# GpSimd and ScalarE order behind the mixing: residual roots, low parts of the weights, and two normalisings

## The chip, the cores and the metric

One Trainium2 chip, 8 cores. Every core runs the same program on other data: core c owns one tile of 128 tokens of one of the two sequences, and computes what its tile needs of the whole sequence. The cores do not talk to each other. The metric is the device time of the slowest core, in microseconds (us), as the median of several runs.

## The reference

Two layers, each an attention-like part and a feed-forward part, with a layernorm in front of each part and one on its result, and a residual sum:

```python
x = x + ln(mix(ln(x)))     # mix: weight * blockmask(32x32), 512 -> 512
x = x + ln(ffn0(ln(x)))    # silu(h Wg + bg) * (h Wu + bu), then Wd + bd; inner size 1376
x = x + ln(att(ln(x)))     # one head of 128, over 512 tokens
x = x + ln(ffn1(ln(x)))    # ternary weights, int8 truncation
```

x is 2 sequences of 512 tokens by 512 features in float32.

## The kernel before

**High and low parts.** Each float32 product is made of three products of rounded parts: an operand is rounded to a high part (a copy on ScalarE, `xT_high`, `gu_high`, `d_high`, `g_high`), and its low part is the difference, taken on VectorE or GpSimd (`xT_low`, `gate_low`, `up_low`, `down_low`, `product_low`). GpSimd's low parts read two tensors in SBUF, and so do VectorE's `up_low`, `down_low` and `product_low`; `xT_low` and the residuals read one of their two from PSUM.

**The stretch of the change.** Behind the masked mixing, four token tiles of 128 are taken in two halves, tiles 0 and 1, then 2 and 3. For a tile t, VectorE takes the statistics of the mixing's result (`result_norm("mix", ..)`, L774 and L777), GpSimd the root of the variance (`root("mix", t)`, L438), VectorE the residual sum (`residual`, L808) and the statistics of the new x (`norm("in1", t)`), GpSimd `root("in1", t)`, VectorE the shift -mean * root (`in_shift`, L798). ScalarE then writes the normalised tile y (`norm_in`, L601), TensorE transposes it (`transpose_tile`, L1188), ScalarE rounds it (`xT_high`, L544) and VectorE takes the low part (`xT_low`, L869).

**Feed-forward.** `gate_up(u)` (L1177, L1178, L1181) computes unit u, one chunk of 128 inner features for one half of the tokens or for all; the first three units are chunks 0 to 2 of tiles 0 and 1, the next three the same chunks of tiles 2 and 3. A unit is a gate half of 12 matmuls and an up half of 12. `silu`, `product`, `g_high` and `product_low` make its result, and `down(u)` (L1169 to L1171) multiplies that by the down weights. TensorE's order here: the mixing's high parts of tiles 2 and 3, some idle matmuls, transposes of in1 tile 0, the low parts of mix tile 2, transposes of in1 tile 1, the low parts of mix tile 3, units 0 and 1, down(0), unit 2, transposes of in1 tiles 2 and 3, down(1), unit 3.

**What sets the order.** Each engine runs its own instructions strictly in the order written, with waits on semaphores between them; there is no planner. On GpSimd (L499 to L516) roots and low parts share one queue. gate_low(g) and up_low(g) are the low parts of feed-forward chunk g, down_low(g) those of its down weights; chunks 0 and 1 are done whole by GpSimd, and from chunk 2 on VectorE takes the up parts, from chunk 2 on the down parts too. up_low(2) on VectorE waits until GpSimd's two up parts are done.

On VectorE the order behind the residual of mix tile 2 is: `product(0)`, statistics of in1 tile 2 with `product_low(0)` between their two steps, `up_low(2)`, `in_shift("in1", 2)`, `product(1)`, the residual of mix tile 3, statistics of in1 tile 3, its shift.

SyncE's queue loads the weights in order into four raw buffers; `load_gu(g)` waits for the low parts of the chunk that had the buffer, `load_d(g)` for its down_low, and what stands behind a waiting load waits too:

```python
            def load_d(g):
                if g >= NR:
                    wait_d_split(sp, g - NR)
                sp.dma_start(raw_d[:, g % NR], ffn_d[g // NI, g % NI]).then_inc(d_loaded[g % NR], 16)
```

Of the kernel before, what the change touches and what calls it, by code (L numbers as in the profile page):

```python
# [76 lines left out]
T_IN0, T_IN1, T_IN2, T_IN3 = 0, TT, 2 * TT, 3 * TT  # L77
# [22 lines left out]
def raw_place(g):  # L100

    place = g if g < ATT_AT else g + 2
    return place % NR, place // NR + (place % NR < 2 or g < ATT_AT)
# [28 lines left out]
def build_two_layers(nc, x_in, w_mix, mask, ffn_gu, ffn_d, b_gate, b_up, w_qkv, b_qk, b_v,  # L132
                     w_o, b_o, identity, block_ones, out):
    with ExitStack() as ctx:
# [77 lines left out]
        acc = ctx.enter_context(nc.psum_tensor("acc", [P, TT, D], F32))  # L212
# [123 lines left out]
        def wait_gu_split(eng, g):  # L336

            eng.wait_ge(gate_lo_ready, g + 1)
            eng.wait_ge(up_lo_ready, g + 1)
# [90 lines left out]
        @block.gpsimd  # L430
        def _(pool):
            G = nc.gpsimd

            def root(*norm):

                e = NORM[norm]
                pool.wait_ge(aggr_done, e + 1)
                G.tensor_tensor(rstd[:, e:e + 1], mv[:, e, 1:2], minus_half[:], ALU.pow).then_inc(rstd_ready, 1)  # L438

            def gate_low(g):  # L440

                r, (hi, lo) = raw_place(g)[0], gu_parts(g)
                pool.wait_ge(gu_hi_ready, g + 1)
                G.tensor_tensor(lo[:, 0].rearrange("p k m -> p (k m)"), raw_gu[:, r, 0:KC * P],  # L444
                                f32(hi[:, 0].rearrange("p k m -> p (k m)")),
                                ALU.subtract).then_inc(gate_lo_ready, 1)

            def up_low(g):

                r, (hi, lo) = raw_place(g)[0], gu_parts(g)  # L450
                pool.wait_ge(gu_hi_ready, g + 1)
                if g == NI + 7:
                    pool.wait_ge(up_lo_ready, g)
                G.tensor_tensor(lo[:, 1].rearrange("p k m -> p (k m)"), raw_gu[:, r, KC * P:],
                                f32(hi[:, 1].rearrange("p k m -> p (k m)")),
                                ALU.subtract).then_inc(up_lo_ready, 1)

            def down_low(g):

                pool.wait_ge(d_hi_ready, g + 1)  # L460
                G.tensor_tensor(wd_lo[:, down_slot(g)], raw_d[:, g % NR], f32(wd_hi[:, down_slot(g)]),
                                ALU.subtract).then_inc(d_lo_ready, 1)

            def set_bias_row(u):

                (par, c), (_, t0, t1) = g_place(u), UNITS[u]
                wait_down(pool, before_in_g(u))  # L470
                for part, value in ((g_hi, 1.0), (g_lo, 0.0)):
                    G.memset(f32(part[ROWS:, par, c:c + (t1 - t0) * P]), value).then_inc(bias_row_set, 1)
                    set_bias_row.calls += 1
                    pool.wait_ge(bias_row_set, set_bias_row.calls)

            set_bias_row.calls = 0

            def mask_chunk(k):

                pool.wait_ge(keep_ready, k // 2 + 1)  # L480
                pool.wait_ge(mix_loaded[k], 16)
                G.tensor_tensor(masked_w[:, k].rearrange("p (b c) -> p b c", c=BLK),  # L482
                                stage[:, k].rearrange("p (b c) -> p b c", c=BLK),
                                keep[:, k].unsqueeze(2).broadcast_to([P, D // BLK, BLK]), ALU.mult).then_inc(masked, 1)

            def attw_low(k):

                pool.wait_ge(attw_hi_ready, 1 + k // 2)
                G.tensor_tensor(chunk(wide_lo, k), attw[:, k * D:(k + 1) * D], f32(chunk(wide_hi, k)),
                                ALU.subtract).then_inc(attw_lo_ready, 1)  # L490

            G.memset(idle[:], 0.0).then_inc(zeros_set, 1)
            G.memset(minus_half[:], -0.5).then_inc(half_set, 1)
            G.memset(ones_blk[:], 0.0).then_inc(ones_set, 1)
            pool.wait_ge(half_set, 1)
            pool.wait_ge(ones_set, 1)
            for b in range(P // BLK):
                G.memset(ones_blk[b * BLK:(b + 1) * BLK, b * BLK:(b + 1) * BLK], 1.0).then_inc(ones_set, 1)
            for k in range(KC):  # L499
                mask_chunk(k)  # L500
            root("mix", 0)
            root("mix", 1)
            gate_low(0)
            root("in1", 0)
            up_low(0)
            root("in1", 1)
            gate_low(1)
            up_low(1)
            down_low(0)
            root("mix", 2)  # L510
            root("mix", 3)
            gate_low(2)
            root("in1", 2)
            down_low(1)
            root("in1", 3)
            for g in range(3, EARLY - 1):  # L516
                gate_low(g)
                if g in (ATT_AT - 1, ATT_AT):
                    for k in range(*HALVES[g - ATT_AT + 1]):
                        attw_low(k)  # L520
            pool.wait_ge(gate_lo_ready, EARLY - 1)
            set_bias_row(LAST_A)
            gate_low(EARLY - 1)
            pool.wait_ge(gate_lo_ready, EARLY)
            set_bias_row(NU - 1)
            for t0, t1 in HALVES:
                for name in ("ffn0", "in2"):
                    root(name, t0)
                    root(name, t1 - 1)
            gate_low(NI + 7)  # L530
            up_low(NI + 7)
            gate_low(NI + 8)
            root("att", 0)
            root("in3", 0)
            root("ffn1", 0)
# [3 lines left out]
        def _(act):  # L539
            S = nc.scalar  # L540

            def xT_high(first, t, src):
                act.wait_ge(transposed, first + t + 1)
                S.copy(xT_hi[:, :, tok(t)], src.rearrange("p (k m) -> p k m", k=KC)).then_inc(xT_hi_ready, 1)  # L544
# [7 lines left out]
            def d_high(g):  # L552
                act.wait_ge(d_loaded[g % NR], 16 * (g // NR + 1))
                wait_d_slot(act, g)
                S.copy(down_parts(g)[0], raw_d[:, g % NR]).then_inc(d_hi_ready, 1)  # L555
# [38 lines left out]
            def norm_in(name, t, first):  # L594

                e = NORM[name, t]
                act.wait_ge(in_shift_ready, SCALED.index((name, t)) + 1)
                act.wait_ge(y_ready, first + t)
                if first > 0:
                    act.wait_ge(transposed, first - TT + t + 1)  # L600
                S.activation(y[:, t], x[:, t], ACT.Identity, bias=neg_mr[:, e:e + 1],  # L601
                             scale=1.0 if name == "in0" else rstd[:, e:e + 1]).then_inc(y_ready, 1)
# [22 lines left out]
            gu_high(1)  # L625
            norm_in("in1", 0, T_IN1)
            d_high(0)
            xT_high(T_IN1, 0, acc[:, 0])
            norm_in("in1", 1, T_IN1)
            d_high(1)  # L630
            xT_high(T_IN1, 1, acc[:, 1])
            act.wait_ge(bias_loaded, 32)
            silu(0)
            split_high(2)
# [133 lines left out]
        def _(dve):  # L768
# [42 lines left out]
            def own_shift(name):  # L811

                e = NORM[name, 0]
                V.tensor_scalar(neg_mr[:, e:e + 1], mv[:, e, 0:1], rstd[:, e:e + 1], -1.0,
                                ALU.mult, ALU.mult).then_inc(neg_mr_ready, 1)
# [51 lines left out]
            def xT_low(first, t, src):  # L867
                dve.wait_ge(xT_hi_ready, first + t + 1)
                V.tensor_tensor(xT_lo[:, :, tok(t)], src.rearrange("p (k m) -> p k m", k=KC),  # L869
                                f32(xT_hi[:, :, tok(t)]), ALU.subtract).then_inc(xT_lo_ready, 1)  # L870
# [84 lines left out]
            in_shift("in1", 1)  # L955
            xT_low(T_IN0, 3, ring[:, 3])
            xT_low(T_IN1, 0, acc[:, 0])
            own_shift("mix")
            xT_low(T_IN1, 1, acc[:, 1])
            result_norm("mix", A_MIX, 2)  # L960
            result_norm("mix", A_MIX, 3)
            residual("mix", 2, acc[:, 2])
# [201 lines left out]
        def _(pe):  # L1164
# [78 lines left out]
            def gate_up(u):  # L1243
                i, t0, t1 = UNITS[u]
                par, c, (w_hi, w_lo) = u % 2, toks(t0, t1), gu_parts(i)
                pe.wait_ge(xT_hi_ready, T_IN1 + t1)
                wait_gu_split(pe, i)
                for a, (used, ready) in enumerate(((silu_done, gate_ready), (prod_ready, up_ready))):
                    if u >= 2:
                        pe.wait_ge(used, u - 1)  # L1250
                    matmuls_late(ring[:, 2 * par + a, c],
                                 [((w_hi[:, a, k], w_lo[:, a, k]), xT(k, c)) for k in range(KC)],
                                 1, lambda: pe.wait_ge(xT_lo_ready, T_IN1 + t1)).then_inc(ready, 1)
# [274 lines left out]
```

## Time and profile before

| | us |
|---|---|
| runs | 191.73, 174.2, 173.7 (median 174.2) |
| the profiled execution's own time | 174.0 |
| its span, first to last instruction, on core 6 | 172.2 |
| spans of the eight cores | 170.4 to 172.2 |
| TensorE matmul busy | 160.2 (93%) |
| VectorE busy | 119.7 (70%) |
| ScalarE busy | 88.4 (51%) |
| GpSimd busy | 63.1 (37%) |

The profile is of core 6. Times in it count from its first instruction. PE is TensorE's matmuls, PEld its weight loads, DVE is VectorE, ACT ScalarE, POOL GpSimd, SPq the DMA issues of SyncE. A row of the timeline has the start, the duration, the engine, the line and the tiles; the bracket at its end says how long the engine was idle before it and what released it. Matmuls are pipelined, so a row's duration is longer than the pace at which they follow each other.

### The profile page before, as it was taken

How to read it: one execution, taken by the hardware profiler on the slowest of the kernel's cores; microseconds unless marked ns; L12 is line 12 of the kernel's file. 1: busy time of each engine (PE TensorE's matmuls, PEld its weight loads, DVE VectorE, ACT ScalarE, POOL GpSimd, SP SyncE). 2: the span in 40 equal slices, each digit the busy share in tenths (PEclk: the TensorE clock that was granted, in tenths of full speed). 3: DMA queues.
4: the chain of work that ended last, by engine and by line, in shares of the span. 5: the costliest groups of instructions: out<-in, count | busy, mean ns of one | idle time of the engine just before them, and what ended most of it. 6: DMA issues, size and time to landing. Idle time of an engine off the chain costs nothing.

```text
span 172.2 us, 2887 instructions; the slowest of 8 cores (170.4 to 172.2 us)
## 1 busy us (share of the span) xinstructions
PE 160.2 (93%) x1029; PEld 140.6 (82%) x1029; DVE 119.7 (70%) x224; ACT 88.4 (51%) x156; POOL 63.1 (37%) x67
## 2 busy tenths in 40 slices
PE   7839999999999999999999999999999999999950
PEld 7728776999999888888888989999799897888940
DVE  0557678684977566377978774757799778986544
ACT  3603566555755835175573545422576795663520
POOL 2008249781344559153734442542221642000001
PEclk9995799999999999999999999999999999999996
DMA  5897698344066400699997755340000000200001
GB/s 151 108 334 223 186 234 292 119 146 122 2 235 192 185 0 0 229 245 323 301 311 202 227 181 183 122 170 19 0 0 2 4 2 0 61 4 0 0 0 61
DMA packets 9518, 22.28 MB, mean 129 GB/s; under 512 B 1568, under 2 KB 1952, under 8 KB 9504
## 3 DMA queue, kind: packets, MB, share of 16 engines
q1 hardware_dynamic: 9360, 22.04, 42.9%
q8 instruction: 8, 0.13, 0.3%
q10 hardware_dynamic: 144, 0.07, 0.2%
q14 instruction: 6, 0.05, 0.1%
HBM read 21.84 MB, written 0.26 MB: 128 GB/s over the span
## 4 chain that ended last, share of the span: by engine, by line
PE 70%; issue 14%; DMA 5%; DVE 5%; ACT 2%; SPq 1%; POOLq 0%; POOL 0%; DVEq 0%
PE ring L1177 13%; PE ring L1178 13%; PE ring L1181 13%; PE acc L1169 6%; PE acc L1170 6%; PE acc L1171 6%; DMA raw_gu<-mask_dram 5%; PE acc L1216 3%; PE acc L1233 2%; PE acc L1188 2%; PE ring L1194 1%; PE acc L1223 1%; DVE stats L774 1%; ACT y L601 1%; PE acc L1181 1%
## 5 line engine op out<-in xcount | busy, mean ns | idle before, releaser
L444 POOL TENSOR_TENSOR wgu_lo<-raw_gu,wgu_hi 128x512 fp32r<-128x512 f32 x18 | 29.4, 1634 | 37.2 <-ACT wgu_hi L550 37.2
L1177 PE MATMUL ring<-xT_hi,wgu_hi 128*128 128x256 f32 (+1 forms) x120 | 35.6, 319 | 0.0
L1178 PE MATMUL ring<-xT_hi,wgu_lo 128*128 128x256 f32 (+1 forms) x120 | 35.6, 318 | 0.0
L438 POOL TENSOR_TENSOR rstd<-mv,minus_half 128x1 f32<-128x1 f32 x19 | 10.8, 567 | 46.9 <-DVE mv L777 46.9
L1177 PEld LDWEIGHTS ring<-xT_hi,wgu_hi 128*128 128x128 f32 x120 | 22.8, 190 | 2.3 <-ACT xT_hi L544 0.4
L1178 PEld LDWEIGHTS ring<-xT_hi,wgu_lo 128*128 128x128 f32 x120 | 22.8, 190 | 1.8
L1181 PE MATMUL ring<-xT_lo,wgu_hi 128*128 128x256 f32 (+1 forms) x120 | 23.5, 318 | 0.0
L579 ACT CAST g_hi<-y 128x256 fp32r<-128x256 f32 (+2 forms) x17 | 8.0, 470 | 29.9 <-DVE y L930 29.8
L550 ACT CAST wgu_hi<-raw_gu 128x1024 fp32r<-128x1024 f32 x20 | 20.8, 1047 | 4.7 <-DMA raw_gu<-ffn_gu_dram 4.7
L860 DVE TENSOR_TENSOR wd_lo<-raw_d,wd_hi 128x512 fp32r<-128x512 f32 x16 | 22.9, 1437 | 0.0
L840 DVE TENSOR_TENSOR wgu_lo<-raw_gu,wgu_hi 128x512 fp32r<-128x512 f32 x17 | 14.9, 878 | 8.7 <-ACT wgu_hi L550 8.7
L1181 PEld LDWEIGHTS ring<-xT_lo,wgu_hi 128*128 128x128 f32 x120 | 18.5, 191 | 1.6
L1169 PE MATMUL acc<-wd_hi,g_hi 128*128 128x512 f32 x40 | 15.8, 396 | 0.0
L1170 PE MATMUL acc<-wd_lo,g_hi 128*128 128x512 f32 x40 | 15.7, 392 | 0.0
L1171 PE MATMUL acc<-wd_hi,g_lo 128*128 128x512 f32 x40 | 15.6, 390 | 0.0
L930 DVE SCALAR_TENSOR_TENSOR y<-ring,bu,y 128x256 f32<-128x256 f32 (+1 forms) x17 | 9.5, 559 | 8.0 <-issue 4.3
L569 ACT ACTIVATE y<-ring,bg 128x256 f32<-128x256 f32 (+1 forms) x17 | 9.1, 536 | 10.4 <-PE ring L1181 10.3
L939 DVE TENSOR_TENSOR g_lo<-y,g_hi 128x256 fp32r<-128x256 f32 (+2 forms) x17 | 8.7, 511 | 7.2 <-ACT g_hi L579 7.2
L555 ACT CAST wd_hi<-raw_d 128x512 fp32r<-128x512 f32 x18 | 11.0, 614 | 0.0
L774 DVE BATCH_NORM_STATS2 stats<-x 128x6 f32<-128x512 f32 x12 | 8.3, 688 | 3.8 <-DMA x<-x_in_dram 3.7
L482 POOL TENSOR_TENSOR raw_gu<-raw_gu,keep 128x512 f32<-128x512 f32 x4 | 4.6, 1170 | 11.6 <-DVE keep L881 10.9
L1171 PEld LDWEIGHTS acc<-wd_hi,g_lo 128*128 128x128 f32 x40 | 7.5, 188 | 1.6
(210 smaller groups left out, 342.6 us busy)
## 6 DMA issues: line engine op xcount, KB each, us to landing
raw_gu<-ffn_gu_dram SPq DMA_DIRECT2D x22, 512.0 KB, 5.9
raw_d<-ffn_d_dram SPq DMA_DIRECT2D x22, 256.0 KB, 6.0
x<-x_in_dram SPq DMA_DIRECT2D x4, 256.0 KB, 6.9
raw_gu<-mask_dram SPq DMA_DIRECT2D x4, 256.0 KB, 8.4
raw_gu<-w_mix_dram SPq DMA_DIRECT2D x4, 256.0 KB, 9.9
raw_gu<-w_qkv_dram SPq DMA_DIRECT2D x1, 768.0 KB, 4.8
bo<-b_o_dram SPq DMA_DIRECT2D x1, 256.0 KB, 3.0
raw_gu<-w_o_dram SPq DMA_DIRECT2D x1, 256.0 KB, 5.1
```

The source lines that it names most:

```text
L438: G.tensor_tensor(rstd[:, e:e + 1], mv[:, e, 1:2], minus_half[:], ALU.pow).then_inc(rstd_ready, 1)
L444: G.tensor_tensor(lo[:, 0].rearrange("p k m -> p (k m)"), raw_gu[:, r, 0:KC * P], f32(hi[:, 0].rearrange("p k m -> p (k m)")), ALU.subtrac ...
L550: S.copy(gu_parts(g)[0].rearrange("p a k m -> p (a k m)"), raw_gu[:, r]).then_inc(gu_hi_ready, 1)
L555: S.copy(down_parts(g)[0], raw_d[:, g % NR]).then_inc(d_hi_ready, 1)
L840: V.tensor_tensor(lo[:, 1].rearrange("p k m -> p (k m)"), raw_gu[:, r, KC * P:], f32(hi[:, 1].rearrange("p k m -> p (k m)")), ALU.subtract ...
L860: V.tensor_tensor(lo, raw_d[:, g % NR], f32(hi), ALU.subtract).then_inc(d_lo_ready, 1)
L1169: nc.tensor.matmul(dst, w_hi, m_hi, start=first, stop=False)
L1170: nc.tensor.matmul(dst, w_hi, m_lo, start=False, stop=False)
L1171: ins = nc.tensor.matmul(dst, w_lo, m_hi, start=False, stop=last)
L1177: nc.tensor.matmul(dst, w[0], m[0], start=start and q == 0, stop=False)
L1178: nc.tensor.matmul(dst, w[late], m[1 - late], start=False, stop=False)
L1181: ins = nc.tensor.matmul(dst, w[1 - late], m[late], start=False, stop=stop and q == len(terms) - 1)
```

## The change

It moves calls in three written orders and splits one wait. On GpSimd, the roots of in1 tiles 0 and 1 go ahead of all low parts, and the roots of mix tiles 2 and 3 ahead of up_low(1) and down_low(0). On ScalarE, the normalising of in1 tile 1 goes ahead of the rounding of tile 0, and d_high(1) behind the rounding of tile 1. On VectorE, own_shift("mix"), an instruction on 128x1, goes behind the low part of in1 tile 1. On TensorE, the gate half of a unit waits only for the gate weights' low part, and the up half for the up weights'. No instruction is added or taken away but for where the wait stands.

```diff
--- before.py
+++ after.py
@@ -500,15 +500,15 @@
                 mask_chunk(k)
             root("mix", 0)
             root("mix", 1)
+            root("in1", 0)
+            root("in1", 1)
             gate_low(0)
-            root("in1", 0)
             up_low(0)
-            root("in1", 1)
             gate_low(1)
+            root("mix", 2)
+            root("mix", 3)
             up_low(1)
             down_low(0)
-            root("mix", 2)
-            root("mix", 3)
             gate_low(2)
             root("in1", 2)
             down_low(1)
@@ -625,10 +625,10 @@
             gu_high(1)
             norm_in("in1", 0, T_IN1)
             d_high(0)
+            norm_in("in1", 1, T_IN1)
             xT_high(T_IN1, 0, acc[:, 0])
-            norm_in("in1", 1, T_IN1)
+            xT_high(T_IN1, 1, acc[:, 1])
             d_high(1)
-            xT_high(T_IN1, 1, acc[:, 1])
             act.wait_ge(bias_loaded, 32)
             silu(0)
             split_high(2)
@@ -955,8 +955,8 @@
             in_shift("in1", 1)
             xT_low(T_IN0, 3, ring[:, 3])
             xT_low(T_IN1, 0, acc[:, 0])
+            xT_low(T_IN1, 1, acc[:, 1])
             own_shift("mix")
-            xT_low(T_IN1, 1, acc[:, 1])
             result_norm("mix", A_MIX, 2)
             result_norm("mix", A_MIX, 3)
             residual("mix", 2, acc[:, 2])
@@ -1244,8 +1244,9 @@
                 i, t0, t1 = UNITS[u]
                 par, c, (w_hi, w_lo) = u % 2, toks(t0, t1), gu_parts(i)
                 pe.wait_ge(xT_hi_ready, T_IN1 + t1)
-                wait_gu_split(pe, i)
-                for a, (used, ready) in enumerate(((silu_done, gate_ready), (prod_ready, up_ready))):
+                for a, (split, used, ready) in enumerate(((gate_lo_ready, silu_done, gate_ready),
+                                                          (up_lo_ready, prod_ready, up_ready))):
+                    pe.wait_ge(split, i + 1)
                     if u >= 2:
                         pe.wait_ge(used, u - 1)
                     matmuls_late(ring[:, 2 * par + a, c],
```

## Rows read from the trace of the kernel before

**Rows 1.** Windows: stretch and length; busy (xcount) PE PEld DVE ACT POOL; clock, DMA, GB/s

```profile
8.00:12.00 4.00, 1.33 (x23) 1.19 (x21) 1.50 (x3) 0.48 (x1) 0.00 (x0) 1.00 0.93 313
12.00:20.00 8.00, 7.63 (x33) 6.08 (x31) 6.77 (x15) 3.42 (x6) 4.60 (x4) 0.57 0.83 220
43.80:123.00 79.20, 79.20 (x452) 69.84 (x452) 55.23 (x72) 39.14 (x62) 35.77 (x27) 1.00 0.54 170
```

**Rows 2.** Timeline, TensorE, 28 to 43 us: start, us, engine, line, operation, tiles

```profile
28.04 0.66 PE L1188 MATMUL acc<-ident,y 128*128 128x128 f32 x4
...
30.09 0.65 PE L1188 MATMUL acc<-ident,y 128*128 128x128 f32 x4 [0.31 <-ACT y L601]
30.50 1.18 PE L1239 MATMUL acc<-wide_hi,xT_lo 128*128 128x512 f32 x4
31.51 0.29 PE L1177 MATMUL ring<-xT_hi,wgu_hi 128*128 128x256 f32 x1
...
38.66 0.28 PE L1177 MATMUL ring<-xT_hi,wgu_hi 128*128 128x256 f32 x1
...
41.54 1.03 PE L1188 MATMUL acc<-ident,y 128*128 128x128 f32 x8
42.33 0.47 PE L1169 MATMUL acc<-wd_hi,g_hi 128*128 128x512 f32 x1
```

**Rows 3.** Timeline of ScalarE: the normalisings (L601), and one later down cast

```profile
27.17 0.81 ACT L601 ACTIVATE y<-x,neg_mr,rstd 128x512 f32<-128x512 f32 x1 [1.22 <-DVE neg_mr L798]
...
29.22 0.82 ACT L601 ACTIVATE y<-x,neg_mr,rstd 128x512 f32<-128x512 f32 x1
...
40.76 0.82 ACT L601 ACTIVATE y<-x,neg_mr,rstd 128x512 f32<-128x512 f32 x1
...
49.32 0.62 ACT L555 CAST wd_hi<-raw_d 128x512 fp32r<-128x512 f32 x1
```

**Rows 4.** Timeline of VectorE, 25 to 40 us

```profile
25.44 0.20 DVE L777 BATCH_NORM_AGGREGATE mv<-stats 128x2 f32<-128x9 f32 x1
...
26.92 0.21 DVE L798 TENSOR_SCALAR neg_mr<-mv,rstd 128x1 f32<-128x1 f32 x1 [0.66 <-POOL rstd L438]
27.05 0.68 DVE L774 BATCH_NORM_STATS2 stats<-x 128x6 f32<-128x512 f32 x1
27.77 0.20 DVE L777 BATCH_NORM_AGGREGATE mv<-stats 128x2 f32<-128x9 f32 x1
...
35.70 0.59 DVE L939 TENSOR_TENSOR g_lo<-y,g_hi 128x256 fp32r<-128x256 f32 x1
...
36.32 0.64 DVE L840 TENSOR_TENSOR wgu_lo<-raw_gu,wgu_hi 128x512 fp32r<-128x512 f32 x1
37.41 0.21 DVE L798 TENSOR_SCALAR neg_mr<-mv,rstd 128x1 f32<-128x1 f32 x1 [0.44 <-POOL rstd L438]
...
39.34 0.41 DVE L939 TENSOR_TENSOR g_lo<-y,g_hi 128x256 fp32r<-128x256 f32 x1
```

**Rows 5.** Timeline of GpSimd, roots (L438) and one gate_low (L444)

```profile
26.34 0.55 POOL L438 TENSOR_TENSOR rstd<-mv,minus_half 128x1 f32<-128x1 f32 x1
...
33.82 0.55 POOL L438 TENSOR_TENSOR rstd<-mv,minus_half 128x1 f32<-128x1 f32 x1 [0.26 <-DVE mv L777]
34.71 1.30 POOL L444 TENSOR_TENSOR wgu_lo<-raw_gu,wgu_hi 128x512 fp32r<-128x512 f32 x1 [0.34 <-ACT wgu_hi L550]
36.48 0.89 POOL L438 TENSOR_TENSOR rstd<-mv,minus_half 128x1 f32<-128x1 f32 x1 [0.47 <-DVE mv L777]
```

**Rows 6.** Timeline of VectorE and GpSimd together, 49.4 to 52 us

```profile
49.45 0.69 DVE L840 TENSOR_TENSOR wgu_lo<-raw_gu,wgu_hi 128x512 fp32r<-128x512 f32 x1 [0.52 <-ACT wgu_hi L550]
49.50 1.80 POOL L444 TENSOR_TENSOR wgu_lo<-raw_gu,wgu_hi 128x512 fp32r<-128x512 f32 x1 [3.22 <-ACT wgu_hi L550]
...
50.06 1.78 DVE L860 TENSOR_TENSOR wd_lo<-raw_d,wd_hi 128x512 fp32r<-128x512 f32 x1
```

**Rows 7.** Timeline of SyncE's DMA issues: the load of d(4)

```profile
32.44 0.33 SPq L389 DMA_DIRECT2D raw_d<-ffn_d_dram  x1
```

## The prediction

> **What bounds the kernel now.** I read the spans of the cores first (170.4 to 172.2 us; core 6, which the page profiles, is the slowest), then the windows, then the order of time on each engine between 24 and 46 us. TensorE is the bound behind the mixing: from 43.80 to 123.00 it is busy for all of 79.20 us, at the full granted clock [rows 1]. So a microsecond that TensorE gains or loses before 43.8 has nothing behind it that soaks it up, and I carry it to the end one to one.
>
> Ahead of that, one place is open. TensorE's rows [rows 2] show the transposes of in1's first token tile at 28.04 and those of the second only at 30.09, with an idle mark that names ScalarE's y. ScalarE [rows 3] starts that second normalising at 29.22 and ends it at 30.04. Two things hold it: its root stands behind a low part on GpSimd, and on ScalarE it stands behind the rounding of tile 0. gate_up(0) follows at 31.51. The stretch from there to the second pair of tiles has no TensorE gap: unit 2 runs from 38.66 to 41.54, eight transposes (in1 tiles 2 and 3) from 41.54, down(1) from 42.33 [rows 2]. But that is close: the last normalising ends at 40.76 + 0.82 = 41.58 [rows 3], and tile 3's transposes are reached at about 41.54 + 0.79/2 = 41.94. **The slack of tile 3 is under 0.4 us**, and this is the number that the change has to respect.
>
> **The first half, a gain.** On DVE the statistics of in1 tile 0 are aggregated at 25.44 + 0.20 = 25.64 [rows 4], but the root starts at 26.34 because gate_low(0) is on GpSimd before it [rows 5]. With the root ahead it ends near 25.64 + 0.1 + 0.55 = 26.3 (0.1 for passing on is my estimate). The in-shift, 26.92 before, moves to about 26.3, and the aggregate of tile 1, which follows that shift by 27.77 - 26.92 = 0.85 and takes 0.20, ends near 27.35 [rows 4]. Root 1 is then done at 28.0, its shift starts at once, ScalarE follows 0.25 after a shift's start (27.17 against 26.92 [rows 3, 4]): the second normalising runs 28.3 to 29.1, with xT_high(0) and d_high(1) behind it now.
>
> TensorE isn't ready for it then. Four transposes take 30.50 - 30.09 = 0.41, so the first mixing of the low parts starts at 28.45, and the same four matmuls take at most 31.51 - 30.50 = 1.01 later on [rows 2]: it is free at 29.46, and y has been there since 29.1. The transposes come at 29.46 instead of 30.09. From there to gate_up(0) I keep the interval of before (1.42): **30.88 instead of 31.51, 0.63 gained.** Moving xT_high(0) behind a normalising costs nothing: it may end near 29.7, and what needs it, gate_up(0), also needs xT_high(1), near 30.7.
>
> **The second half, a loss.** GpSimd did gate_low(0), up_low(0), gate_low(1), up_low(1) and down_low(0) between 25 and 32.4 and still waited for mix root 2. Now the in1 roots are waited for ahead of them, and the two last of these low parts stand behind both mix roots. On DVE the mix statistics follow xT_low of in1 tile 1, which comes 0.63 earlier; the moved own_shift stands between them now and costs about 0.13, the pace of such a short instruction (27.05 - 26.92 [rows 4]). So root mix 3 moves from 33.82 by -0.63 + 0.13 to 33.32 and ends at 33.87 [rows 5]. In the old order one low part (34.71, 1.30) and then root in1 2 (36.48) came next. In the new order three low parts come next.
>
> Undisturbed, one costs 1.30 [rows 5]. Here they won't be undisturbed. At 49.45 and 49.50 DVE's up_low and GpSimd's gate_low start together: DVE takes 0.69 and ends at 50.14, GpSimd takes 1.80 and ends 1.16 after that; DVE's next subtraction is issued at 50.06 and ends at 51.84, 0.54 after GpSimd [rows 6]. So they take turns. In the old order product_low(0) at 35.70 ended 0.28 after GpSimd's gate_low(2) (36.29 against 36.01), and up_low(2) at 36.32 stretched the root at 36.48 to 0.89 [rows 4, 5]. In the new order product_low(0) is issued at 35.70 - 0.63 = 35.07, so both of these DVE subtractions fall between GpSimd's low parts:
> up_low(1) 33.87 to 35.17; product_low(0) to 35.45 (+0.28); down_low(0) to 36.61 (+1.16); up_low(2) to 37.15 (+0.54); gate_low(2) to 38.31 (+1.16); root in1 2 to 38.86 (+0.55); in-shift 38.90.
> It started at 37.41 [rows 4]: **1.49 later.** Queued behind that shift on DVE are product(1), the residual of mix 3, the statistics of in1 3, then its root and shift. Each starts when the one before it is done, as it did, so I shift the rest of the chain whole: the last normalising ends at 41.58 + 1.49 = 43.07, tile 3's transposes start at 43.12, and down(1) after 0.40 more, at **43.52 instead of 42.33, 1.19 later.**
>
> TensorE's own account gives the same. It reaches unit 2 at 38.66 - 0.63 = 38.03, waits for gate_low(2) until about 38.4 (0.37 lost), does unit 2 in 2.88 and tile 2's transposes in 0.40, is at tile 3 at 41.68 and stands until 43.12 (1.44 lost): -0.63 + 0.37 + 1.44 = +1.18.
>
> At this place the Trainium skill is worth weighing. Its page "SBUF — State Buffer", section "Who interferes with whom", says that a VectorE instruction with two SBUF inputs contends with a GpSimd instruction that reads SBUF, that order of issue decides, and that the loser is blocked fully. The turns in the rows agree, which speaks against this order; but the blocked ones ended 0.28 to 0.54 after the other rather than their whole time, so by the rule at its word the sum would be larger (rival 3).
>
> **Edits that cost nothing.** The split wait in gate_up: unit 1's gate half starts at 30.88 + 2.88 = 33.76, and up_low(1) is ready at 35.17, just when the up half begins (33.76 + 1.44 = 35.20). Without the split that would be 1.4 us of waiting; with it, 0 to 0.1. down(0) is due at 36.64 and down_low(0) ends at 36.61: also a tie, 0 to 0.1. All of that lies inside the 1.44 that TensorE waits at tile 3. own_shift's result is used at the x shift after 45 us.
> SyncE's queue is moved too: load_d(4) waits for down_low(0) and goes from 32.44 [rows 7] to about 36.6; load_gu(5), load_d(5) and the attention biases stand behind it. d(4) was used at 49.32 [rows 3], 16.9 us after its issue; 4.2 less leaves it covered.
>
> **Sum.** 174.0 us is the profiled execution's own time, its span 172.2. 174.0 + 1.2 = 175.2. The runs of before are 173.7, 174.2 and one far off at 191.73; their median of 174.2 is 0.2 above the profiled one, and I leave the forecast at **175.2**.
>
> **Rivals.**
> 1. The gain is kept (other side): GpSimd gets through in time, so tile 3 is not late. Then 174.0 - 0.6 = 173.4. For it: the gap at 30.09 goes for sure. Against: tile 3 would have to be ready at 41.68 - 0.37 = 41.31, so the shift of in1 2 at about 37.1, 1.8 us before my 38.90, more than one whole low part. The sign turns where the root in1 2 ends 1.2 us before my 38.86, near 37.7. Chance 0.12.
> 2. DVE's two subtractions do not come between the low parts: 33.87 + 3 x 1.30 + 0.55 = 38.32, the shift at 38.36, 0.95 late; down(1) 0.65 late: 174.6. Chance 0.15.
> 3. Each blocked instruction takes its whole time after the other ends: 0.41 (product_low at 39.34), 1.30, 0.64 and 1.30 instead of 0.28, 1.16, 0.54 and 1.16, so 0.51 more: 175.7 [rows 4, 5]. This is the page's rule at its word. The trace has no such case so far. Chance 0.08.
> 4. The gap at tile 3 lets TensorE's clock fall. From 8 to 12 TensorE was busy for 1.33 of 4 us, and the granted clock from 12 to 20 was 0.57, so 1.2 GHz for most of it: 8 x 0.43 = 3.4 us of work lost, 178.6 [rows 1]. Against: here it would be busy for some 2.5 of 4 us. Chance 0.05.
>
> **How the numbers follow.** Forecast 0.55, rivals 0.12, 0.15, 0.08 and 0.05, and 0.05 for what I have not seen. The forecast's own range is 174.7 to 175.7 (the first half taken at 0.5 to 0.75, the ties at 0 to 0.1 each). With rivals 2 and 3 that is 0.78; the range 173.9 to 176.1 holds these with the scatter of the runs and leaves out rivals 1 and 4. Two per cent, 3.5 us, is about what a measurement of this kernel can tell from no change. Faster by that: nothing above gives it, 0.01. Slower by that: rival 4 and a little, 0.06. Within: 0.93.
>
> **What would show it.** Right: the second tile's transposes near 29.5 with no idle mark; gate_up(0) near 30.9; three low parts after root mix 3 with DVE subtractions between them; root in1 2 ending near 38.9; TensorE idle for 1.4 us before tile 3, released by ScalarE's y; down(1) near 43.5; no gap after. Wrong: root in1 2 ending before 37.7, a gap at unit 1's up half, a granted clock under 1.0 after 42, or a gap behind 44 that before hadn't.

## The result, and the profile after

The changed kernel takes 175.37 us in the median (174.6 to 176.31, 7 runs), against 174.2 us before (the median of 7 runs too): a ratio of 1.0073 with an interval of 1.0045 to 1.01. It is slower, by 0.8 to 1.7 us, and less than 2% off. 175.2 was forecast, in a range of 173.9 to 176.1. In some runs the cores of one die show a lower granted clock and the time is longer: the medians keep such runs and the ratios leave them out, and fill_idle, root2_ahead, psum_in and no_split are given from a second chip, as on their first (185 us for the kernel before) every run was of that kind.

The first line of the page of the changed kernel (the profiled core is 7):

```profile
span 172.9 us, 2887 instructions; the slowest of 8 cores (170.2 to 172.9 us)
```

The cores' start differs from run to run, so times are best counted from a mark that all of them pass. I take the first high matmul of the mixing of tiles 2 and 3 (L1233). In the kernel before, on its profiled core, the row of TensorE's timeline is:

```profile
23.71 0.47 PE L1233 MATMUL acc<-wide_hi,xT_hi 128*128 128x512 f32 x1 [0.33 <-ACT xT_hi L544]
```

From there to down(1), 42.33 in [rows 2], it is 18.62 us, and 148.5 us to the end of the span of 172.2. **"The stretch" below is that way from the mark to down(1).** It is worth having: on the eight cores before it lies between 18.60 and 18.64 us, and in the changed kernel between 19.63 and 19.66, while the mark itself lies anywhere from 20.7 to 23.7 us into the span.

TensorE's timeline of the changed kernel, to be held against [rows 2] (0.30 us are to be added to a time here, as the mark is at 23.41 and not 23.71):

```profile
23.41 0.47 PE L1233 MATMUL acc<-wide_hi,xT_hi 128*128 128x512 f32 x1 [0.33 <-ACT xT_hi L544]
...
27.72 0.60 PE L1188 MATMUL acc<-ident,y 128*128 128x128 f32 x4
28.09 1.17 PE L1239 MATMUL acc<-wide_hi,xT_lo 128*128 128x512 f32 x4
29.09 0.60 PE L1188 MATMUL acc<-ident,y 128*128 128x128 f32 x4
...
30.46 0.30 PE L1177 MATMUL ring<-xT_hi,wgu_hi 128*128 128x256 f32 x1
...
38.00 0.36 PE L1177 MATMUL ring<-xT_hi,wgu_hi 128*128 128x256 f32 x1
...
40.95 0.60 PE L1188 MATMUL acc<-ident,y 128*128 128x128 f32 x4
42.65 0.66 PE L1188 MATMUL acc<-ident,y 128*128 128x128 f32 x4 [1.10 <-ACT y L601]
43.06 0.47 PE L1169 MATMUL acc<-wd_hi,g_hi 128*128 128x512 f32 x1
```

The second transposes follow at 29.09, with no idle mark now. gate_up(0) starts 7.05 us behind the mark, 7.80 before: the first half gained 0.75 us. Then the second pair of transposes, one row of eight in [rows 2], has fallen in two: tile 2's at 40.95, tile 3's at 42.65 with ScalarE's y as what it waited for. down(1) is 19.65 us behind the mark, 1.03 later than before. From the mark to the end of the span it is 149.5 us, 1.0 more than before: what was lost before down(1) is lost at the end.

Where y of tile 3 was held is seen on GpSimd, whose order is the change. Its timeline (before: [rows 5]):

```profile
25.41 0.55 POOL L438 TENSOR_TENSOR rstd<-mv,minus_half 128x1 f32<-128x1 f32 x1 [1.03 <-DVE mv L777]
27.12 0.55 POOL L438 TENSOR_TENSOR rstd<-mv,minus_half 128x1 f32<-128x1 f32 x1 [1.16 <-DVE mv L777]
...
32.88 0.55 POOL L438 TENSOR_TENSOR rstd<-mv,minus_half 128x1 f32<-128x1 f32 x1 [0.26 <-DVE mv L777]
33.41 1.29 POOL L454 TENSOR_TENSOR wgu_lo<-raw_gu,wgu_hi 128x512 fp32r<-128x512 f32 x1
34.66 1.54 POOL L461 TENSOR_TENSOR wd_lo<-raw_d,wd_hi 128x512 fp32r<-128x512 f32 x1
36.16 1.74 POOL L444 TENSOR_TENSOR wgu_lo<-raw_gu,wgu_hi 128x512 fp32r<-128x512 f32 x1
37.87 0.54 POOL L438 TENSOR_TENSOR rstd<-mv,minus_half 128x1 f32<-128x1 f32 x1
```

The first two rows are the in1 roots, now ahead of all low parts, with 1.03 and 1.16 us of idle time in front of them. Behind root mix 3 (32.88) come up_low(1), down_low(0) and gate_low(2), without a gap, and only then root in1 2 at 37.87. Two of the three take 1.54 and 1.74 us instead of 1.29. VectorE's timeline (before: [rows 4]) says why:

```profile
34.64 0.41 DVE L939 TENSOR_TENSOR g_lo<-y,g_hi 128x256 fp32r<-128x256 f32 x1
...
35.07 1.68 DVE L840 TENSOR_TENSOR wgu_lo<-raw_gu,wgu_hi 128x512 fp32r<-128x512 f32 x1
38.44 0.21 DVE L798 TENSOR_SCALAR neg_mr<-mv,rstd 128x1 f32<-128x1 f32 x1 [1.70 <-POOL rstd L438]
```

product_low(0) is issued at 34.64, ends at 35.05, 0.35 after up_low(1) on GpSimd (33.41 + 1.29 = 34.70); down_low(0) ends 1.15 after that, at 36.20; up_low(2), issued at 35.07, ends 0.55 later at 36.75; gate_low(2) 1.15 later at 37.90. They take turns, in the order written in the prediction. product_low(0) itself was not held up: it was issued only 0.06 us before up_low(1) ended and takes 0.41 us, as it does at 39.34 in [rows 4]. The three behind it were. The in-shift of in1 2 then waits 1.70 us for its root and starts at 38.44. ScalarE's timeline (before: [rows 3]) carries it on:

```profile
27.95 0.82 ACT L601 ACTIVATE y<-x,neg_mr,rstd 128x512 f32<-128x512 f32 x1 [0.37 <-DVE neg_mr L798]
...
41.78 0.81 ACT L601 ACTIVATE y<-x,neg_mr,rstd 128x512 f32<-128x512 f32 x1 [1.21 <-DVE neg_mr L798]
...
49.49 0.61 ACT L555 CAST wd_hi<-raw_d 128x512 fp32r<-128x512 f32 x1
```

The second normalising of the first half starts at 27.95, the last of all at 41.78, after its own wait for a shift, and ends at 42.59; TensorE's tile 3 starts 0.06 later. The windows (busy time of PE, PEld, DVE, ACT, POOL, the granted clock, then DMA):

```profile
41.00:43.40 2.40, 1.30 (x11) 1.02 (x10) 1.03 (x3) 1.62 (x4) 0.50 (x1) 1.00 0.84 179
43.80:123.00 79.20, 79.20 (x452) 69.84 (x451) 55.28 (x72) 39.64 (x63) 35.33 (x27) 1.00 0.61 171
```

Between 41 and 43.4 TensorE is busy for 1.30 of 2.40 us, and the clock stays at its full level there and behind it. From 43.80 to 123 it is busy all the time, as in [rows 1]. The DMA issue of d(4) on SyncE (before: [rows 7]):

```profile
36.23 0.33 SPq L389 DMA_DIRECT2D raw_d<-ffn_d_dram  x1
```

36.23 instead of 32.44, and its use by ScalarE is at 49.49 in the rows above.

### The profile page after: what moved, and what is told of

Same layout as the page of the kernel before. It is cut to its first block, busy times and chain, and to the rows that moved or that the text cites. A ratio compares the mean times of both kernels' runs of the same rounds, so it can differ in the third digit from the quotient of the medians.

```text
span 172.9 us, 2887 instructions; the slowest of 8 cores (170.2 to 172.9 us)
## 1 busy us (share of the span) xinstructions
PE 160.2 (93%) x1029; PEld 140.3 (81%) x1029; DVE 120.0 (69%) x224; ACT 88.7 (51%) x156; POOL 63.0 (36%) x67
## 4 chain that ended last, share of the span: by engine, by line
PE 62%; issue 15%; DVE 7%; DMA 6%; POOL 5%; ACT 2%; SPq 2%; POOLq 0%; DVEq 0%
PE ring L1178 11%; PE ring L1181 11%; PE ring L1177 11%; DMA raw_gu<-w_mix_dram 6%; PE acc L1170 5%; PE acc L1169 5%; PE acc L1171 5%; DVE stats L774 2%; PE acc L1233 2%; PE acc L1216 2%; PE acc L1188 2%; POOL rstd L438 1%; PE acc L1223 1%; SPq L401 1%; POOL wgu_lo L444 1%
## 5 line engine op out<-in xcount | busy, mean ns | idle before, releaser
L444 POOL TENSOR_TENSOR wgu_lo<-raw_gu,wgu_hi 128x512 fp32r<-128x512 f32 x18 | 29.7, 1651 | 35.8 <-ACT wgu_hi L550 35.8
L438 POOL TENSOR_TENSOR rstd<-mv,minus_half 128x1 f32<-128x1 f32 x19 | 10.4, 549 | 48.3 <-DVE mv L777 48.3
L840 DVE TENSOR_TENSOR wgu_lo<-raw_gu,wgu_hi 128x512 fp32r<-128x512 f32 x17 | 17.0, 1002 | 8.4 <-ACT wgu_hi L550 8.4
L860 DVE TENSOR_TENSOR wd_lo<-raw_d,wd_hi 128x512 fp32r<-128x512 f32 x16 | 21.7, 1358 | 0.1
```

What stands on the lines that cost most here:

```text
L840: V.tensor_tensor(lo[:, 1].rearrange("p k m -> p (k m)"), raw_gu[:, r, KC * P:], f32(hi[:, 1].rearrange("p k m -> p (k m)")), ALU.subtract ...
L860: V.tensor_tensor(lo, raw_d[:, g % NR], f32(hi), ALU.subtract).then_inc(d_lo_ready, 1)
```

## The experiments

The theory: **the order on GpSimd puts root in1 2 behind three low parts, which take turns with VectorE; it comes too late for tile 3, and TensorE waits more there than it gained at the second transposes.** The rivals: ScalarE's new order makes the loss; the later weight loads make it; waits on TensorE just add up.

All in one table; "to the end" is from the mark to the core's last instruction, and both columns are the middle of eight cores.

| kernel | stretch, us | to the end, us | time, us (before beside it) | ratio and interval |
|---|---|---|---|---|
| before | 18.62 | 148.6 | | |
| the changed kernel | 19.64 | 149.5 | 175.37 (174.2) | 1.0073, 1.0045 to 1.01 |
| fill_idle | 18.4 | 148.3 | 173.68 (174.05) | 0.9984, 0.9951 to 1.0017 |
| root2_ahead | 18.85 | 148.7 | 174.5 (174.05) | 1.0027, 0.9994 to 1.006 |
| psum_in | 19.2 | 149.05 | 174.32, 174.73, 175.71, 189.81 (174.05) | too few runs for one |
| no_split | 19.65 | 149.55 | 175.28 (174.05) | 1.007, 1.0044 to 1.0097 |
| pool_alone | 20.33 | 150.2 | 175.95 (173.89) | 1.0102, 1.0046 to 1.0158 |
| act_alone | 18.34 | 148.2 | 173.9 (173.89) | 0.999, 0.996 to 1.0021 |
| late_loads | 18.62 | 148.5 | 173.74 (173.89) | 0.9984, 0.9949 to 1.0018 |
| fill_root2 | 17.87 | 147.8 | 173.36 (173.89) | 0.996, 0.9928 to 0.9992 |

### Less ahead of root in1 2: fill_idle

The idle time ahead of the second in1 root is filled with a low part, and up_low(1) goes ahead of the mix roots, as it was.

```diff
             root("in1", 0)
-            root("in1", 1)
             gate_low(0)
+            root("in1", 1)
             up_low(0)
             gate_low(1)
+            up_low(1)
             root("mix", 2)
             root("mix", 3)
-            up_low(1)
             down_low(0)
```

> The changed kernel, but gate_low(0) stands between the two in1 roots on GpSimd, and up_low(1) ahead of the mix roots 2 and 3. In the changed kernel GpSimd is idle for 1.03 and 1.16 us ahead of those in1 roots, and a low part takes 1.29. Theory (what stands ahead of root in1 2 on GpSimd sets the loss): the second in1 root is 0.1 us later, which the 0.3 us that y waits for TensorE covers; only down_low(0) and gate_low(2) stand behind root mix 3, root in1 2 ends 1.25 us earlier, tile 3's wait on TensorE shrinks from 1.34 to some 0.5 us; from the first high matmul of mix tile 2 to down(1) 18.4 us against 19.65 in the changed kernel and 18.62 in the kernel before; time 0.2 us below the kernel before, 174.0. Rival (the order on ScalarE or the later weight loads make the loss): as the changed kernel, 1.2 us above before, 175.4.

> The same kernel as fill_idle, for its time on another chip: the undisturbed die showed 18.4 us to down(1) and 148.3 us from the first high matmul of mix tile 2 to the last instruction, against 148.6 in the kernel before and 149.5 in the changed one. Theory: 0.3 us below before. Rival (the later part of the kernel gives it back): as the changed kernel, 1 us above before.

GpSimd's timeline, the in1 roots with gate_low(0) between them, then gate_low(2) and root in1 2:

```profile
25.52 0.55 POOL L438 TENSOR_TENSOR rstd<-mv,minus_half 128x1 f32<-128x1 f32 x1 [1.03 <-DVE mv L777]
26.03 1.30 POOL L444 TENSOR_TENSOR wgu_lo<-raw_gu,wgu_hi 128x512 fp32r<-128x512 f32 x1
27.28 0.55 POOL L438 TENSOR_TENSOR rstd<-mv,minus_half 128x1 f32<-128x1 f32 x1
...
34.76 1.55 POOL L444 TENSOR_TENSOR wgu_lo<-raw_gu,wgu_hi 128x512 fp32r<-128x512 f32 x1
36.27 1.00 POOL L438 TENSOR_TENSOR rstd<-mv,minus_half 128x1 f32<-128x1 f32 x1
```

TensorE's timeline at tiles 2 and 3:

```profile
40.59 0.60 PE L1188 MATMUL acc<-ident,y 128*128 128x128 f32 x4
41.50 0.66 PE L1188 MATMUL acc<-ident,y 128*128 128x128 f32 x4 [0.31 <-ACT y L601]
```

gate_low(0) fits in nearly whole: the second root starts where it ends, and no later second transposes follow (5.69 us behind the mark, 5.68 in the changed kernel). The wait in front of tile 3 has an idle mark of 0.31 us instead of 1.10, and the stretch is 18.4 us, as the theory had it. By the time alone this kernel can't be told from the one before; by the way to the end it is 0.3 us shorter.

### Only the place of root in1 2: root2_ahead

```diff
             down_low(0)
-            gate_low(2)
             root("in1", 2)
+            gate_low(2)
             down_low(1)
```

> The changed kernel with one swap on GpSimd: root in1 2 ahead of gate_low(2). Theory: the root comes at once behind down_low(0) and DVE's up_low(2), ends 1.25 us earlier, in-shift 2 as well; gate_low(2) then ends 0.5 us later and TensorE starts unit 2 0.45 us later; tile 3's wait nearly goes. Net 0.9 us below the changed kernel: 174.4 to 174.5, 0.3 above before; the stretch to down(1) 18.7 us. Rival (loads or ScalarE's order): 175.4, no change against the changed kernel.

> The same kernel as root2_ahead, for its time: the undisturbed die showed 148.8 us from the first high matmul of mix tile 2 to the end. Theory: 0.2 us above before, 0.7 below the changed kernel. Rival: as the changed kernel.

GpSimd's timeline, down_low(0), the root, gate_low(2):

```profile
35.33 1.54 POOL L461 TENSOR_TENSOR wd_lo<-raw_d,wd_hi 128x512 fp32r<-128x512 f32 x1
36.84 0.99 POOL L438 TENSOR_TENSOR rstd<-mv,minus_half 128x1 f32<-128x1 f32 x1
37.80 1.28 POOL L444 TENSOR_TENSOR wgu_lo<-raw_gu,wgu_hi 128x512 fp32r<-128x512 f32 x1
```

TensorE's timeline, the start of unit 2 and the transposes of tiles 2 and 3:

```profile
39.18 0.35 PE L1177 MATMUL ring<-xT_hi,wgu_hi 128*128 128x256 f32 x1 [0.54 <-issue]
...
42.12 1.04 PE L1188 MATMUL acc<-ident,y 128*128 128x128 f32 x8
```

One swapped line takes back 0.8 us of the stretch: the transposes are one row of eight again. What is left over before is at unit 2, which now waits for gate_low(2), as expected: the idle mark of 0.54 names no releaser, but gate_low(2) ends at 37.80 + 1.28 = 39.08, and unit 2 starts 0.10 behind that, as it does in the changed kernel (38.00 against 37.90). By the time alone this kernel can't be told from the one before.

### The turns with VectorE: psum_in

Here VectorE's up_low(2) subtracts from the mixing's tile 2 in PSUM and not from the raw up weights, so this kernel leaves out the true low part of that chunk.

```diff
-                V.tensor_tensor(lo[:, 1].rearrange("p k m -> p (k m)"), raw_gu[:, r, KC * P:],
+                V.tensor_tensor(lo[:, 1].rearrange("p k m -> p (k m)"), acc[:, 2] if g == 2 else raw_gu[:, r, KC * P:],
```

> The changed kernel, but DVE's up_low(2) takes its first operand from PSUM (the mixing's tile 2, not the raw weights), so the up weights' low part of chunk 2 is another number; all else is kept. Theory (DVE instructions with both operands in SBUF take turns with GpSimd): up_low(2) takes 0.68 instead of 1.68 us, gate_low(2) 1.29 instead of 1.74, root in1 2 ends 0.45 us earlier, tile 3's wait on TensorE falls from 1.34 to some 1.1 us and unit 2 starts 0.27 us earlier: 0.45 us below the changed kernel, 174.9 to 175.0. If instructions run beside each other and only look long: no change, 175.4. If the whole loss comes from taking turns: 174.2.

> The same kernel as psum_in (the up weights' low part of chunk 2 is another number), for its time: the undisturbed die showed 149.05 us to the end. Theory: 0.5 us above before, 0.4 below the changed kernel. Rival: as the changed kernel, 1 us above before.

GpSimd's timeline, down_low(0), gate_low(2), root in1 2:

```profile
35.13 1.54 POOL L461 TENSOR_TENSOR wd_lo<-raw_d,wd_hi 128x512 fp32r<-128x512 f32 x1
36.64 1.30 POOL L444 TENSOR_TENSOR wgu_lo<-raw_gu,wgu_hi 128x512 fp32r<-128x512 f32 x1
37.89 0.55 POOL L438 TENSOR_TENSOR rstd<-mv,minus_half 128x1 f32<-128x1 f32 x1
```

VectorE's timeline, the same up_low(2) with one operand in PSUM:

```profile
35.55 0.65 DVE L840 TENSOR_TENSOR wgu_lo<-acc,wgu_hi 128x512 fp32r<-128x512 f32 x1
```

With one operand out of SBUF, up_low(2) takes 0.65 us and not 1.68 while GpSimd is at work, and gate_low(2) 1.30 and not 1.74. The root starts 0.45 us earlier (counted from the mark, 23.88 there), and the stretch is 0.44 us shorter. product_low(0) still takes its turn (down_low(0) 1.54). So of the loss, the turn of this one instruction is 0.44 us. Its four times, 174.32 to 189.81, say nothing on half a microsecond.

### A longer wait ahead of the same wait: no_split

```diff
-                for a, (split, used, ready) in enumerate(((gate_lo_ready, silu_done, gate_ready),
-                                                          (up_lo_ready, prod_ready, up_ready))):
-                    pe.wait_ge(split, i + 1)
+                wait_gu_split(pe, i)
+                for a, (used, ready) in enumerate(((silu_done, gate_ready), (prod_ready, up_ready))):
```

> The changed kernel without the split of the wait: unit 1's gate half waits for up_low(1) too. Theory: TensorE stands for some 1.4 us at unit 1 (33.34 to 34.8), and its wait at tile 3 shrinks by as much, since that tile's y comes as late as before: time as the changed kernel, 175.4, within 0.3. Rival (waits on TensorE add up): 1.3 us above the changed kernel, 176.7.

> The same kernel as no_split, for its time: the undisturbed die showed 149.5 us to the end, as the changed kernel. Theory: 1 us above before. Rival (TensorE's added wait counts): 2.3 us above before.

TensorE's timeline, unit 1's first matmul and the transposes of tiles 2 and 3:

```profile
35.23 0.36 PE L1177 MATMUL ring<-xT_hi,wgu_hi 128*128 128x256 f32 x1 [1.32 <-POOL wgu_lo L454]
...
42.45 1.28 PE L1188 MATMUL acc<-ident,y 128*128 128x128 f32 x8
```

and its weight loads at tile 3:

```profile
43.06 0.42 PEld L1188 LDWEIGHTS acc<-ident,y 128*128 128x128 f32 x4 [0.26 <-ACT y L601]
```

TensorE waits 1.32 us for up_low(1) at unit 1, and only 0.26 is left at tile 3. The stretch and the time are those of the changed kernel. Tile 3's y sets the end of the stretch, and this wait of TensorE before it is inside it.

### The orders of GpSimd and ScalarE apart: pool_alone and act_alone

pool_alone is the changed kernel with ScalarE's old order, so it still has the split wait and the moved own_shift; act_alone is the kernel before with the new one, the same lines the other way round:

```diff
-            norm_in("in1", 1, T_IN1)
             xT_high(T_IN1, 0, acc[:, 0])
-            xT_high(T_IN1, 1, acc[:, 1])
+            norm_in("in1", 1, T_IN1)
             d_high(1)
+            xT_high(T_IN1, 1, acc[:, 1])
```

> The changed kernel with ScalarE's old order (rounding of tile 0, then the second normalising, then d_high(1), then the rounding of tile 1). Theory: the second normalising stands behind the rounding again, so the first half gains only 0.1 us and not 0.75; the loss at root in1 2 stays whole and starts 0.7 us later: 0.7 us above the changed kernel, 176.0 to 176.1, and the stretch from the first high matmul of mix tile 2 to down(1) 20.3 us. Rival (ScalarE's order makes the loss): at or below the kernel before, 174.2.

> The kernel before with ScalarE's new order alone. Theory: the second normalising starts right behind its shift, at 28.94 instead of 29.22, so TensorE's second transposes and all behind them come 0.28 us earlier; GpSimd's chain to root in1 2 hangs on the same statistics and moves along: 0.3 us below before, 173.9, the stretch to down(1) 18.35 us. Rival (ScalarE's order makes the loss): above before.

GpSimd's timeline in pool_alone, root mix 3 and root in1 2 (its mark is at 25.09):

```profile
35.24 0.55 POOL L438 TENSOR_TENSOR rstd<-mv,minus_half 128x1 f32<-128x1 f32 x1 [0.26 <-DVE mv L777]
...
40.23 0.54 POOL L438 TENSOR_TENSOR rstd<-mv,minus_half 128x1 f32<-128x1 f32 x1
```

ScalarE's timeline in act_alone, the second normalising (its mark is at 24.65):

```profile
29.88 0.82 ACT L601 ACTIVATE y<-x,neg_mr,rstd 128x512 f32<-128x512 f32 x1 [0.44 <-DVE neg_mr L798]
```

In pool_alone root in1 2 ends 15.68 us behind the mark (40.23 + 0.54 - 25.09), 15.00 in the changed kernel; in act_alone the second normalising starts 5.23 behind it, 5.51 before. GpSimd's order, with these two small edits, loses 1.7 us of stretch (20.33 against 18.62), ScalarE's alone gains 0.28 (18.34; too little for the time to show), and together they lose 1.02. The two do not add up, since the early in1 roots help the first half only where ScalarE takes the second normalising early: in pool_alone the second transposes are 6.30 us behind the mark, 6.38 before, 5.68 with both.

### The weight loads: late_loads

```diff
                 if g >= NR:
-                    wait_d_split(sp, g - NR)
+                    wait_d_split(sp, max(g - NR, 1))
```

> The kernel before, but the load of d(4) waits for down_low(1) and not down_low(0): it is issued near 38.7 instead of 32.44, and the loads of gu(5), d(5) and the attention biases behind it. Theory (the later loads of the changed kernel cost nothing): as before, 174.2, within 0.3. Rival (the loads make the loss): 0.5 us or more above before.

SyncE's issues of d(4) and gu(5) (the mark is at 22.37):

```profile
37.32 0.33 SPq L389 DMA_DIRECT2D raw_d<-ffn_d_dram  x1
37.75 0.38 SPq L384 DMA_DIRECT2D raw_gu<-ffn_gu_dram  x1
```

d(4) goes out 14.95 us behind the mark, 8.73 in the kernel before [rows 7], and 12.82 in the changed one. Stretch, way to the end and time are those of before. The later loads cost nothing.

### Both repairs: fill_root2

The edits of fill_idle and root2_ahead together.

> Both repairs on the changed kernel: gate_low(0) between the in1 roots, up_low(1) ahead of the mix roots, and root in1 2 ahead of gate_low(2). Theory: root in1 2 ends near 36.1 (38.41 in the changed kernel), tile 3's y is there when TensorE comes, gate_low(2) ends near 37.3 and unit 2 is due at 37.6: the first half's 0.75 us is kept whole; the stretch to down(1) 17.9 us, time 0.7 us below before, 173.5. If something else holds tile 3: between 173.9 and 174.5.

GpSimd's timeline, gate_low(0) between the in1 roots, then down_low(0), root in1 2 and gate_low(2):

```profile
26.73 1.29 POOL L444 TENSOR_TENSOR wgu_lo<-raw_gu,wgu_hi 128x512 fp32r<-128x512 f32 x1
27.98 0.55 POOL L438 TENSOR_TENSOR rstd<-mv,minus_half 128x1 f32<-128x1 f32 x1
...
34.19 1.30 POOL L461 TENSOR_TENSOR wd_lo<-raw_d,wd_hi 128x512 fp32r<-128x512 f32 x1
36.02 0.89 POOL L438 TENSOR_TENSOR rstd<-mv,minus_half 128x1 f32<-128x1 f32 x1 [0.54 <-DVE mv L777]
36.89 1.29 POOL L444 TENSOR_TENSOR wgu_lo<-raw_gu,wgu_hi 128x512 fp32r<-128x512 f32 x1
```

TensorE's timeline, the transposes of tiles 2 and 3 and down(1):

```profile
41.28 1.04 PE L1188 MATMUL acc<-ident,y 128*128 128x128 f32 x8
42.07 0.47 PE L1169 MATMUL acc<-wd_hi,g_hi 128*128 128x512 f32 x1
```

No wait is left at tile 3, the stretch is 17.87 us, and the gain of the first half, 0.75, is kept whole. This version is faster than the changed kernel and, by a little, than the one before: 0.996 of it, with an interval of 0.9928 to 0.9992. Against the changed kernel only calls on GpSimd have moved; the split wait, own_shift's place and ScalarE's order are as they were.

## Why the prediction was right, and where it was off

**The mechanism held.** The prediction said that the order on GpSimd takes back more than the second transposes gain, with root in1 2 as the place. pool_alone and act_alone put the loss on GpSimd's order, fill_root2 takes all of it away by moving calls on GpSimd alone, root2_ahead puts 0.8 us of it on the place of that root, and late_loads and no_split clear the loads and TensorE's earlier waits.

**The steps, counted from the mark** (the prediction's times less 23.71, the measured ones less 23.41):

| step | predicted | measured |
|---|---|---|
| second transposes | 5.75 | 5.68 |
| gate_up(0) | 7.17 | 7.05 |
| root mix 3 ends | 10.16 | 10.02 |
| root in1 2 ends | 15.15 | 15.00 |
| last normalising ends | 19.36 | 19.18 |
| down(1) | 19.81 | 19.65 |

The one term that was mis-sized stands at the top of this list: the gain of the first half was put at 0.63 and is 0.75. I had taken four transposes at 0.41 and the way from the second transposes to gate_up(0) at the 1.42 of before; they are 0.37 (27.72 to 28.09) and 1.37 (29.09 to 30.46). All later steps are early by that and little more. From root mix 3's end to down(1) the prediction has 9.65 us, the run 9.63. Inside it small misses cancel: product_low(0) ended 0.35 and not 0.28 after up_low(1), since it was not held up, and the five other terms of that sum give 0.08 back together.

**The wait at tile 3** was given as 1.44 us. Tile 2's transposes start at 40.95, and by the pace of 0.37 TensorE is free at 41.32, so it stood for 1.33. Ahead of it, the ties at unit 1 and down(0) and the wait at unit 2 were there and small: down(0) came 0.64 us earlier than before, and unit 2 at 38.00 is 14.59 behind the mark against 14.95 before, 0.36 earlier where I had put 0.26 (38.4 against 38.66).

**One to one** was the assumption for the rest. On the middle of the cores 1.02 us of stretch became 0.9 to the end; on the profiled cores 1.03 became 1.0. In every row of the table the two differences from before agree within 0.15 us. The time's 1.17 us holds the scatter of the start as well. That it comes so near to the 1.2 of the sum is in part luck: by the trace 1.2 was 0.2 to 0.3 too much. The prediction also took 2% for what a measurement of this kernel can tell; the interval of 1.0045 to 1.01 told 0.7%.

**The rivals.** 1 (the gain kept) fell with root in1 2 at 15.00 us; its turning point, 37.7 in the times of before, is 13.99. It became true in fill_root2, where the root ends 12.70 us behind the mark (36.02 + 0.89 - 24.21). 2 (no turns) fell with 1.54 and 1.74 us on GpSimd. 3 (a blocked instruction takes its whole time afterwards) fell too: the three that were held up ended 1.15, 0.55 and 1.15 us after the other, and alone they take 1.29, 0.65 and 1.29. That is close to rival 3, 0.1 to 0.14 us less for each; product_low(0), not held up, says nothing on it, and the prediction's "0.28 to 0.54" left out GpSimd's 1.16 of the same rows. So of the rule of the Trainium skill's page "SBUF — State Buffer", section "Who interferes with whom", the runs bear out who contends: two operands in SBUF do, and psum_in shows that one doesn't. What being blocked fully costs is 0.1 us or a little more below a whole instruction here. 4 (the clock) fell with 1.00 in the windows.

## What to carry to other kernels

Where an engine's queue mixes small steps of a long chain with bulk work, moving the small steps ahead also moves what is waited for ahead: look for the idle time that opens in front of them, and fill it with bulk of that size. Price the order at the latest consumer that has little slack, not only at the wait that is removed: here 0.75 us was gained in front, and a step with under 0.4 us of slack was moved by 1.3. When VectorE and GpSimd both have bulk work that reads two tensors in SBUF, count the turns into the queue's length (here 1.54 and 1.74 us in place of 1.29).

## What was not expected

The way from the mixing to the end is far steadier than the times. In each of the ten profiled executions behind the table all eight cores agree within 0.3 us from the mark to their last instruction (148.5 to 148.7 before, 147.7 to 147.9 in fill_root2), while the mark itself lies between 20.6 and 25.1 us into the span. Nearly all of the scatter between cores and runs was there before the first high matmul of tile 2 was issued. For a change behind that point, the trace counted from such a mark told 0.3 us apart (act_alone, fill_idle), which up to 12 runs of time could not.
